# The end of an audio tower: gate products ahead of layer 1's last step, and a new order of the feed-forward tiles

**Trace summary.** One profiled execution on the slowest core, in us unless ns is written; L12 is line 12 of the kernel. 1 busy time (PEld: TensorE's weight loads), 2 busy tenths in 40 slices (PEclk: granted clock), 3 DMA queues, 4 the chain that ended last, 5 costly groups with the idle time before them and its releaser, 6 DMA issues.

```text
span 569.7 us, 5675 instructions
## 1 busy us (share of the span) xinstructions
PE 480.0 (84%) x1936; PEld 309.1 (54%) x1936; DVE 417.2 (73%) x751; ACT 171.0 (30%) x361; POOL 234.8 (41%) x234
## 2 busy tenths in 40 slices
PE   5899999998697989879768998889698878776665
PEld 4778888887343567667622333323232457555433
DVE  3489998898588969967737687787777689944440
ACT  0123433133122124510023454554455531211101
POOL 1445555463315425860446445444522234322221
PEclk9999999999988978958989998998799988777666
DMA  8999998502910000100000000000000000000000
GB/s 330 423 422 422 421 370 310 213 21 67 445 83 0 2 0 0 38 0 2 0 0 0 2 1 2 0 2 0 1 1 2 0 0 10 10 10 9 9 9 18
DMA packets 8139, 52.08 MB, mean 91 GB/s; under 512 B 936, under 2 KB 1968, under 8 KB 2992
## 3 DMA queue, kind: packets, MB, share of 16 engines
q1 hardware_dynamic: 8112, 51.74, 22.7%
HBM read 50.69 MB, written 1.05 MB: 91 GB/s over the span
## 4 chain that ended last, share of the span: by engine, by line
PE 45%; DVE 32%; POOL 6%; ACT 5%; issue 5%; DMA 5%; SPq 1%; POOLq 0%; DVEq 0%; ACTq 0%
PE ps L1298 15%; PE ps L1445 10%; PE ps L1262 9%; DMA arena<-in_x 5%; PE ps L1526 4%; PE ps L1361 3%; DVE arena L994 2%; POOL arena L504 2%; DVE bst L838 2%; DVE cst L1134 2%; DVE h L1055 2%; DVE pooled L1130 1%; DVE attw L1125 1%; DVE xn L868 1%; POOL arena L428 1%
## 5 line engine op out<-in xcount | busy, mean ns | idle before, releaser
L1298 PE MATMUL ps<-arena 128*128 128x256 f32 x512 | 114.0, 384 | 9.4 <-DMA arena<-in_x 9.4
L1298 PEld LDWEIGHTS ps<-arena 128*128 128x128 f32 x512 | 98.1, 192 | 24.4 <-DMA arena<-in_x 11.0
L398 POOL TENSOR_TENSOR arena<-arena,pooled 128x2048 f32<-128x2048 f32 x16 | 59.0, 3685 | 64.6 <-DVE pooled L925 64.6
L1445 PE MATMUL ps<-arena,h0T 128*64 128x512 f32 x248 | 64.4, 645 | 0.0
L625 ACT ACTIVATE arena<-arena 128x2048 f32<-128x2048 f32 x16 | 30.6, 1911 | 89.1 <-POOL arena L398 89.1
L920 DVE TENSOR_REDUCE pooled<-arena 128x128 f32<-128x2048 f32 x16 | 36.4, 2277 | 19.2 <-DMA arena<-in_xg 19.2
L1361 PE MATMUL ps<-high,x_high_low 128*128 128x512 f32 x128 | 41.4, 441 | 2.3 <-DVE h L1055 2.3
L1526 PE MATMUL ps<-gu_parts,xq_parts 128*128 128x512 f32 (+1 forms) x144 | 39.4, 437 | 2.9 <-DVE arena L1192 2.9
L923 DVE TENSOR_REDUCE pooled<-arena 128x128 f32<-128x2048 f32 x16 | 36.4, 2276 | 4.2 <-PE ps L1262 4.2
L932 DVE TENSOR_REDUCE pooled<-arena 128x128 f32<-128x2048 f32 x16 | 36.4, 2277 | 1.4 <-ACT arena L625 1.4
L1526 PEld LDWEIGHTS ps<-gu_parts,xq_parts 128*128 128x128 f32 x144 | 31.6, 227 | 10.0 <-issue 4.0
(11 more groups left out here) (178 smaller groups left out, 849.0 us busy)
## 6 DMA issues: line engine op xcount, KB each, us to landing
arena<-in_xg SPq DMA_DIRECT2D x16, 1024.0 KB, 15.5
arena<-in_x SPq DMA_DIRECT2D x15, 1024.0 KB, 13.6
arena<-in_lstm_w SPq DMA_DIRECT2D x1, 4096.0 KB, 23.0
arena<-in_convw SPq DMA_DIRECT2D x3, 1024.0 KB, 17.1
arena<-in_experts SPq DMA_DIRECT2D x1, 2048.0 KB, 9.5
arena<-in_w_gu SPq DMA_DIRECT2D x1, 1408.0 KB, 11.7
params<-in_params SPq DMA_DIRECT2D x1, 1038.0 KB, 26.3
arena<-in_convw SPq DMA_DIRECT2D x2, 512.0 KB, 6.1
```

Of the source, the lines that this page charges most:

```text
L398: pool.tensor_tensor(xg[n % XG], xg[n % XG], bc(mean[:, c % 2, cc * CR + r0:cc * CR + r0 + P].unsqueeze(2), [P, P, BS]), ALU.subtract).the ...
L1298: ins = e.matmul(ps[:, 2 * (c % 2) + o, 0:CR], convw[:, k, cc, o * P:(o + 1) * P], xin[:, k // 4, k % 4, cc], start=(k == 0 and cc == 0), ...
L1445: ins = e.matmul(ps[u * SEQ:(u + 1) * SEQ, bank], src[:, cc], lstm_w[:, w, cc, u], start=(start and cc == 0), stop=(stop and cc == DC - 1))
```

**Timings so far.**

| what | before |
|---|---|
| time, median of 3 | 571.92 us (571.63 to 572.25) |
| profiled execution, its time | 571.57 us |
| its span | 569.7 us |
| TensorE busy (matmul) | 480.0 us, 84% |
| VectorE busy | 417.2 us, 73% |
| ScalarE busy | 171.0 us, 30% |
| GpSimd busy | 234.8 us, 41% |

**Task.**

```python
def _slstm(input_seq, layer_params):
    ...
    gates = x @ w_ih.T + h @ w_hh.T + bias   # i, f: exp; g: tanh; o: sigmoid
    c = f_g * c + i_g * g_g
    h = o_g * jnp.tanh(c)
...
proj_out = jax.nn.gelu(lstm_out @ proj_w.T + proj_b, approximate=False)
x = proj_out + input_seq          # then a layernorm, and h = h + that

def _L1_ffn_ref(x, w_gate, w_up, w_down):      # on _layernorm(h); I = 704
    gate = fp4_linear(x, w_gate)
    y = fp4_linear(x, w_up)
    h = jax.nn.silu(gate) * y
    return fp4_linear(h, w_down)
h = h + _L1_ffn_ref(_layernorm(h, axis=-1), ...)
```

**Modification.** Behind the loop tile 0's `gate_up`, its gate on ScalarE and its product on VectorE stand in front of layer 1's last step. The residual moves from GpSimd to VectorE, which reads the down product in PSUM itself; ScalarE's copy of it goes. Tiles 1 to 7 use the Silu function, and VectorE makes one multiplication in place of two; tile 0 keeps the tanh form. VectorE's work of a tile is split in two (product, scales), and the order of tiles is written out on each engine. One `gate_up` more runs ahead of the first `turn_hq`. `turn_hq` waits for the residual before only its last two transposes. In the loop `turn_xq`, `keep_xq` and `low_xq` move to later places of the same step.

```diff
@@ -529,10 +528,6 @@
                 pool.wait_ge(xq_diff, j + 1)
                 times_blocks(xn[:, j], xq_slot(j)[0], D, xq_ready)
 
-            def residual(j):
-                pool.wait_ge(down_copied, j + 1)
-                pool.tensor_tensor(res[:, j % 2, 0:D], res[:, j % 2, 0:D], h[:, j], ALU.add).then_inc(res_ready, 1)
-
             weights_unit(0)
             weights_unit(1)
             weights_round(0)
@@ -543,8 +538,6 @@
             for t in range(T):
                 if t >= 4 and t % 2 == 0:
                     inverse_root(t // 2 - 2, 1)
-                if t >= 6 and t % 2 == 0:
-                    low_xq(t // 2 - 3)
                 if t + 2 < WP:
                     if t + 3 < WP:
                         weights_unit(t + 3)
@@ -560,34 +553,34 @@
                     rows_scaled((t - 5) // 2)
                 if t >= 3 and t % 2:
                     skip((t - 3) // 2)
+                if t >= 6 and t % 2 == 0:
+                    low_xq(t // 2 - 3)
             inverse_root(6, 1)
-            low_xq(5)
             inverse_root(6, 1)
             inner_unit(0)
+            inner_scaled(0)
+            low_xq(5)
             skip(7)
-            inner_scaled(0)
-            rows_scaled(6)
             inner_unit(1)
             inverse_root(7, 1)
+            inverse_root(7, 1)
+            rows_scaled(6)
             inner_scaled(1)
-            inverse_root(7, 1)
-            residual(0)
             inner_unit(2)
-            residual(1)
             low_xq(6)
             inner_scaled(2)
+            inner_unit(3)
             rows_scaled(7)
-            inner_unit(3)
-            residual(2)
+            inner_scaled(3)
             inner_unit(4)
-            inner_scaled(3)
-            residual(3)
             low_xq(7)
-            for j in range(4, TILES):
-                if j + 1 < TILES:
-                    inner_unit(j + 1)
-                inner_scaled(j)
-                residual(j)
+            inner_scaled(4)
+            inner_unit(5)
+            inner_unit(6)
+            inner_scaled(5)
+            inner_scaled(6)
+            inner_unit(7)
+            inner_scaled(7)
 
         @block.scalar
         def _(act_e):
@@ -754,11 +747,15 @@
                 e.activation(xq_raw[:, j % 2], src, ACT.Identity).then_inc(xqt_raw, 1)
                 e.activation(xq_place(j)[:, 0], src, ACT.Identity).then_inc(xqt_ready, 1)
 
-            def tanh_gate(j):
+            def gate_of(j):
                 e.wait_ge(gu_ready, j + 1)
                 if j >= 1:
                     e.wait_ge(gu_used, j)
-                e.activation(ff_tanh, gu[j % 2][:, 0:INNER], ACT.Tanh, scale=0.5).then_inc(tanh_ready, 1)
+                if j == 0:
+                    ins = e.activation(ff_act, gu[j % 2][:, 0:INNER], ACT.Tanh, scale=0.5)
+                else:
+                    ins = e.activation(ff_act, gu[j % 2][:, 0:INNER], ACT.Silu)
+                ins.then_inc(gate_ready, 1)
 
             def keep_hqt(j):
                 e.wait_ge(hqt_turned, j + 1)
@@ -768,17 +765,9 @@
                 e.activation(hqt[:, 4, :], ps[:, 7, 0:P], ACT.Identity).then_inc(hqt_ready, 1)
                 e.activation(hqt[0:64, 5, :], ps[0:64, 7, P:2 * P], ACT.Identity).then_inc(hqt_ready, 1)
 
-            def keep_down(j):
-                e.wait_ge(down_ready, j + 1)
-                if j >= 2:
-                    e.wait_ge(out_done[j % 2], 16 * (j // 2))
-                e.activation(res[:, j % 2, 0:D], ps[:, 7, D:2 * D], ACT.Identity).then_inc(down_copied, 1)
-
             for t in range(T):
                 if t >= 2:
                     keep_state1(t - 2)
-                if t >= 6 and t % 2 == 0:
-                    keep_xq(t // 2 - 3)
                 lstm_act(0, t + 1)
                 if t >= 5 and t % 2:
                     last_norm((t - 5) // 2)
@@ -788,6 +777,8 @@
                 keep_state0(t)
                 if t:
                     lstm_tanh(1, t)
+                if t >= 6 and t % 2 == 0:
+                    keep_xq(t // 2 - 3)
                 if t in (4, 6, 8):
                     keep_gu(t // 2 - 2)
                 if t in (10, 12):
@@ -798,28 +789,32 @@
                     gelu((t - 3) // 2)
                     exp_back()
 
+            gate_of(0)
             keep_state1(T - 2)
             lstm_act(1, T)
+            lstm_tanh(1, T)
             keep_xq(5)
-            lstm_tanh(1, T)
             keep_state1(T - 1)
-            tanh_gate(0)
             gelu(7)
+            gate_of(1)
+            gate_of(2)
             last_norm(6)
-            tanh_gate(1)
             keep_hqt(0)
-            tanh_gate(2)
-            keep_down(0)
+            gate_of(3)
+            gate_of(4)
+            keep_xq(6)
+            keep_hqt(1)
             last_norm(7)
-            for j in range(1, TILES):
-                keep_hqt(j)
-                if j + 2 < TILES:
-                    tanh_gate(j + 2)
-                keep_down(j)
-                if j == 1:
-                    keep_xq(6)
-                if j == 3:
-                    keep_xq(7)
+            keep_hqt(2)
+            gate_of(5)
+            keep_xq(7)
+            gate_of(6)
+            keep_hqt(3)
+            keep_hqt(4)
+            gate_of(7)
+            keep_hqt(5)
+            keep_hqt(6)
+            keep_hqt(7)
 
         @block.vector
         def _(e):
@@ -1182,21 +1177,34 @@
                 round_to_steps(xn[:, j], row_tmp, xq_diff)
                 e.wait_ge(xq_diff, j + 1)
 
-            def inner_scales(j):
+            def inner_product(j):
 
                 x = ff[:, j % 3]
-                e.wait_ge(tanh_ready, j + 1)
+                e.wait_ge(gate_ready, j + 1)
                 if j >= 3:
                     e.wait_ge(hqt_turned, j - 2)
-                link(e.scalar_tensor_tensor(x, ff_tanh, 1.0, gu[j % 2][:, 0:INNER], ALU.add, ALU.mult))
-                e.tensor_tensor(x, x, gu[j % 2][:, INNER:2 * INNER], ALU.mult).then_inc(gu_used, 1)
+                if j == 0:
+                    link(e.scalar_tensor_tensor(x, ff_act, 1.0, gu[0][:, 0:INNER], ALU.add, ALU.mult))
+                    e.tensor_tensor(x, x, gu[0][:, INNER:2 * INNER], ALU.mult).then_inc(gu_used, 1)
+                else:
+                    e.tensor_tensor(x, ff_act, gu[j % 2][:, INNER:2 * INNER], ALU.mult).then_inc(gu_used, 1)
                 e.wait_ge(gu_used, j + 1)
+
+            def inner_scales(j):
+
+                gain = 2.0 if j == 0 else 1.0
                 scale, inv = ff_scales(j)
-                link(e.tensor_reduce(scale, x.rearrange("p (b k) -> p b k", k=BLK), AX_X, ALU.max,
+                link(e.tensor_reduce(scale, ff[:, j % 3].rearrange("p (b k) -> p b k", k=BLK), AX_X, ALU.max,
                                      apply_absolute_value=True))
-                link(e.tensor_scalar(scale, scale, 1.0 / 12.0, 1e-12, ALU.mult, ALU.max))
+                link(e.tensor_scalar(scale, scale, 1.0 / (6.0 * gain), 1e-12, ALU.mult, ALU.max))
                 link(e.reciprocal(inv, scale))
-                e.tensor_scalar(inv, inv, STICKY / 2, None, ALU.mult).then_inc(hq_inv, 1)
+                e.tensor_scalar(inv, inv, STICKY / gain, None, ALU.mult).then_inc(hq_inv, 1)
+
+            def residual(j):
+                e.wait_ge(down_ready, j + 1)
+                if j >= 2:
+                    e.wait_ge(out_done[j % 2], 16 * (j // 2))
+                e.tensor_tensor(res[:, j % 2, 0:D], ps[:, 7, D:2 * D], h[:, j], ALU.add).then_inc(res_ready, 1)
 
             def inner_round(j):
                 e.wait_ge(hq_unit, j + 1)
@@ -1225,29 +1233,50 @@
                     rows_round((t - 5) // 2)
             skip_stats(6)
             gained(6)
+            final_rows(6)
+            inner_product(0)
             lstm_pre(1, T)
+            inner_scales(0)
             lstm_cell(1, T)
-            final_rows(6)
-            inner_scales(0)
+            inner_round(0)
+            inner_product(1)
             last_scale(6)
+            inner_scales(1)
+            inner_product(2)
+            skip_stats(7)
             rows_unit(6)
-            inner_round(0)
-            rows_round(6)
-            inner_scales(1)
-            skip_stats(7)
             gained(7)
             inner_round(1)
             final_rows(7)
+            rows_round(6)
+            inner_product(3)
             inner_scales(2)
+            residual(0)
+            inner_scales(3)
+            inner_round(2)
             last_scale(7)
+            inner_product(4)
             rows_unit(7)
-            inner_round(2)
+            residual(1)
+            inner_scales(4)
             rows_round(7)
-            inner_scales(3)
-            for j in range(3, TILES):
-                if j + 1 < TILES:
-                    inner_scales(j + 1)
-                inner_round(j)
+            inner_round(3)
+            inner_product(5)
+            residual(2)
+            inner_scales(5)
+            inner_product(6)
+            inner_round(4)
```

(39 more changed lines are left out.)

**Predicted.** Behind the recurrent loop a chain through single tiles was taken as the bound, no engine full. That stretch falls from 124 to 93 us, saving 31, and the loop saves 8: 572 - 31 - 8 = 533 us, range 517 to 549.

**Outcome.** The edit saved 7.0% of the run time.

The changed kernel takes 531.38 us (median of 4 runs, 530.92 to 533.03), against 571.77 us for the kernel before on the same chip: a ratio of 0.9305, 95% interval 0.9275 to 0.9335, some 40 us. The profiled execution took 531.53 us, its span is 529.7 us.

The account below looks back on a forecast made before the run.

Parts of the forecast that it names:

- The residual ahead of the scaling sets the period of a tile: Behind the loop, tile j's residual in GpSimd's queue holds up the next tile's last scaling; TensorE then waits 3.96 us.
- What is left is TensorE's 66 us for eight tiles, with VectorE nearly level: Behind the loop, TensorE needs 8.2 us per tile, 66 us for eight; VectorE needs about 5.9 us a tile.
- About 8 us at the start: Start of the stretch behind the loop: about 8 us added for layer 1's last step and tile 7's projection.
- 13 us of drain at a clock of 0.58, and 6 us of stalls: Behind the loop: 13 us added for the last tile's drain at low clock, 6 us where queues still interlock.
- 8 us in the loop: In the loop, layer 1's products fill TensorE's 12.6 us wait for GpSimd; 8 us gained, as the recurrence sets a floor.
- The other side, that the new order makes early work wait behind late work: On ScalarE and VectorE early work waits, each tile keeps 14 us, layer 1 ends 4 us later: 575 us; slower 0.03.

**Why the prediction was right.**

The forecast was 533 us, and 531.38 us was measured. The main cause of the gain is the order of the queues behind the loop, GpSimd's above all: new orders on GpSimd and ScalarE alone, with all work kept, gave 20 of the 40 us, GpSimd's 14 of them. GpSimd scales each tile twice, ahead of VectorE's rounding and behind it, and TensorE's transposes wait for the second. Before, the residual of tile j stood in GpSimd's in-order queue ahead of the last scaling of tile j+1 and the first of tile j+2, so that work which was ready waited for the down product, and TensorE then waited for the scalings. In one tile of the kernel before, the factors of a first scaling were ready at 527.8 us, yet it ran at 531.57 us, behind the residual of 530.89 us:

```profile
527.59 0.18 DVE L1199 TENSOR_SCALAR arena<-arena 128x44 f32<-128x44 f32 x1
...
530.89 0.72 POOL L534 TENSOR_TENSOR pooled<-pooled,h 128x256 f32<-128x256 f32 x1 [10.04 <-ACT pooled L775]
531.57 2.73 POOL L504 TENSOR_TENSOR arena<-arena 128x704 f32<-128x704 f32 x2
```

The Trainium skill, Perfetto Trace Analysis, section Per-engine timelines (under Tensor Engine Instruction), says of ScalarE, VectorE and GpSimd that they "are strict FIFO"; these rows agree.

- *The residual ahead of the scaling sets the period of a tile.* Right, though a second ring lay close under it. TensorE waited 25.0 us behind the loop for GpSimd's scalings before and 3.5 us after. With GpSimd's order alone changed in the kernel before, all work kept, it took 558.26 us, 14 us less; with waits for the residual put into the changed kernel's GpSimd queue, and nothing else, it took 553.49 us, 22 us more.
- *What is left is TensorE's 66 us for eight tiles, with VectorE nearly level.* Right: gate products 34.2, down products 24.1 and transposes 7.5 us make 65.8 us, and between 463.4 and 507 us VectorE is busy 40.39 of 43.60 us. That it sets the pace is shown by the pass over the gate put back on it: seven times 0.89 us cost 6.2 us (537.6 us).
- *About 8 us at the start.* A term that was mis-sized: from the loop's end to tile 1's gate products it is 18.8 us, 14.7 without tile 0's own 4.1. Tile 0's gate products on TensorE and its product and scales on VectorE stand in front of or within layer 1's last step, layer 1's last state is computed 15.4 us after the loop's end (9.3 us before the change), and TensorE idles 7.6 us for it. With tile 0 put behind that step the start is 13.5 us, 9.4 without tile 0's 4.1.
- *13 us of drain at a clock of 0.58, and 6 us of stalls.* Too large: over the last 22.7 us the granted clock was 1.00, and from the end of VectorE's last rounding (520.62 us) to the span's end it is 9.1 us, of which transposes and down product were in the 66 already. Beside the 66 and the start 11.6 us are left, and not 19. That the two errors, of some 7 us each, cancelled is luck: the stretch behind the loop was put at 93 us and is 92.1 us.
- *8 us in the loop.* Right in kind and size: the loop ends 6.6 us earlier in the trace, and with the loop's moves alone the kernel took 563.38 us, some 9 us less (6 to 11). In all traces the loop ends at 444.2 to 445.9 us with the old order in it and at 437.2 to 440.0 us with the new one. TensorE's wait there went nearly whole, some 12.6 us; that less comes back was put down to the recurrence, which no run tried.
- *The other side, that the new order makes early work wait behind late work.* It does so at layer 1's last step, and tile 0's early place there shows no gain: with tile 0 put behind layer 1 the kernel took 530.67 us, not to be told from 531.38, and in the traces the stretch behind the loop was 2.6 us shorter.

One part of the mechanism was not in the forecast: ScalarE's queue made a second chain of the same kind under the first. With GpSimd's order alone the transposes of neighbouring tiles are still 11.6 us apart, because the gate of tile j+2 stands behind the copies of tile j; the gate put ahead of them gave 6 us more (552.15 us), and ScalarE's copy of the down product, which in one tile waits 7 us for TensorE, was then in the gate's way. The sum of what was shown, from 572 us: 7 to 9 us by the loop, 20 by the two orders, 6 by the single pass with Silu, 33 to 35 of 40. The parts were measured in different kernels, and that they add up was not tested. The other 5 to 7 us, about the size of the intervals, would lie with what was changed together and not tried alone: the residual taken off ScalarE and GpSimd, and the deeper run of gate products.

**What to carry to other kernels.**

When an engine waits for a short instruction on another, look at what stood in front of that instruction in its own queue: if that waited for later work, the order is the cost, and a reorder needs no faster instruction. Expect a second chain under the first, and follow the ring of waits through each queue before sizing the gain. Do not carry the old profile's clock over to the end stretch of a new order: here it was 0.58 there before and 1.00 after.

**What was not expected of the hardware.**

Reordering GpSimd alone made VectorE slower: the step of rounding that took 527 ns on average before took 1192 ns. In five of eight tiles it took some 1.6 us: it began 0.4 to 0.5 us after the start of a GpSimd multiplication of 1.6 to 1.7 us and ended 0.4 us after its end. In the changed kernel it averages 565 ns, as its order seldom lets the two meet. The Trainium skill, SBUF — State Buffer, section "SBUF: two separate sides", tells of a port pair that GpSimd and some VectorE instructions (those in a two-port mode, or with two inputs in SBUF) share as an exclusive lock, the loser of which waits for the whole instruction; these rows fit that, but no run shows in which mode this step runs. The new order has such a meeting of its own, in layer 1's last step: a product of 128x128 took 1.50 us beside a GpSimd multiplication, 0.28 us before the change.

TensorE's records became 16.5 us shorter behind the loop with the same products (88.02 to 71.56 us): the down product of tile 6 took 5.79 us before and 3.05 us after.

```profile
549.69 5.79 PE L1262 MATMUL ps<-arena,pooled 128*128 128x256 f32 x12 [1.00 <-ACT pooled L769]
```

```profile
518.01 3.05 PE L1291 MATMUL ps<-arena,pooled 128*128 128x256 f32 x12 [1.00 <-ACT pooled L766]
```

The mean granted clock of the last 20.7 us before was 0.58, near the lower of its two levels (1.2 GHz), and it fell there after waits of 4 to 5 us per tile; over the last 22.7 us after it was 1.00, the upper level (2.4 GHz). So part of what the waits cost was paid in the products behind them.
